# Edge attention of a graph layer: one-hot blocks made on ScalarE from rows of places

**Profile.** The page is one execution under the profiler, slowest core; times in us unless marked ns, Lnnn a source line. Parts: engine busy times, 40 slices in busy tenths (PEclk is TensorE's granted clock), DMA queues, the critical chain, the costliest instruction groups (busy, mean ns, idle before and its releaser), DMA issues. The chain is left out here.

```text
span 9234.8 us, 146190 instructions
## 1 busy us (share of the span) xinstructions
PE 6596.3 (71%) x38037; PEld 4441.2 (48%) x38038; DVE 5932.0 (64%) x10124; ACT 2645.8 (29%) x5520; POOL 4202.9 (46%) x4080
## 2 busy tenths in 40 slices
PE   1278842288886317688667888888888888788595
PEld 1234422277775312266444555555555555455363
DVE  5536641166666668877647888888888888623133
ACT  3004421155553101044312333333333333222121
POOL 4747777677777700000105555555555555200202
PEclk8689975599997559999888999999999999899897
DMA  1200000122222150000035555555555555400222
GB/s 51 59 11 3 3 2 6 43 55 55 55 54 46 31 152 0 0 1 0 12 137 160 168 167 165 166 168 168 165 166 167 167 167 167 114 38 5 105 73 83
DMA packets 583931, 774.49 MB, mean 84 GB/s; under 512 B 205924, under 2 KB 436822, under 8 KB 582094
## 3 DMA queue, kind: packets, MB, share of 16 engines
q0 software_dynamic: 212672, 480.18, 20.1%
q1 hardware_dynamic: 371152, 293.07, 10.8%
HBM read 674.07 MB, written 99.92 MB: 84 GB/s over the span
## 5 line engine op out<-in xcount | busy, mean ns | idle before, releaser
L2643 POOL DMA_INDIRECT kept_XT<-ktable,edge_coli x1248 | 1299.1, 1041 | 1051.3 <-PE edge_pacc L2767 706.7
L1325 POOL DMA_INDIRECT gate_gs<-gate_stable,gate_idx x1056 | 1119.4, 1060 | 356.9 <-issue 336.7
L239 POOL DMA_INDIRECT gate_slots<-places_chunk x1024 | 1052.3, 1028 | 346.3 <-issue 310.4
L2734 PE MATMUL edge_pq<-kept_X,edge_MT 128*128 x3312 | 962.3, 424 | 62.3 <-issue 33.7
L2844 ACT ACTIVATE sums_acc<-edge_pacc x1632 | 638.4, 391 | 1138.4 <-PE edge_pacc L2767 1119.4
L2767 PE MATMUL edge_pacc<-kept_XT,edge_M 128*128 128x264 f32 x2448 | 924.2, 465 | 0.0
L2734 PEld LDWEIGHTS edge_pq<-kept_X,edge_MT 128*128 128x128 f32 x3312 | 508.7, 191 | 481.1 <-issue 473.2
L2766 PE MATMUL edge_pacc<-edge_zb 128*128 128x264 bf16 x1632 | 489.3, 300 | 195.1 <-DVE kept_XT L2963 180.0
L2643 POOL DMA_INDIRECT edge_rest<-ktable,edge_coli x416 | 442.7, 1064 | 314.0 <-PE edge_pacc L2767 198.5
L2900 DVE TENSOR_TENSOR kept_XT<-kept_XT,edge_pep 128x1024 f32<-128x1024 f32 x312 | 381.1, 1222 | 191.4 <-PE edge_pep L2714 172.1
L2907 DVE TENSOR_TENSOR kept_XT<-kept_XT,edge_pq 128x512 f32<-128x512 f32 x622 | 413.0, 685 | 136.9 <-PE edge_pq L2734 118.6
(11 more groups left out here) (608 smaller groups left out, 13250.5 us busy)
## 6 DMA issues: line engine op xcount, KB each, us to landing
edge_attr<-in_edge_attr SPq DMA_DIRECT2D x1664, 32.0 KB
gate_row<-gate_rows SPq DMA_DIRECT2D x134, 256.0 KB
early_experts<-gate_y SPq DMA_DIRECT2D x98, 256.0 KB, 2.2
combine_y<-early_experts SPq DMA_DIRECT2D x28, 896.0 KB, 9.4
edge_mask<-step_mask SPq DMA_DIRECT2D x824, 28.2 KB
kept_XT<-ktable,edge_coli POOLq DMA_INDIRECT x1248
gate_gs<-gate_stable,gate_idx POOLq DMA_INDIRECT x1056
gate_slots<-places_chunk POOLq DMA_INDIRECT x1024, 2.1
```

Of the source, the lines that this page charges most:

```text
L239: nc.gpsimd.indirect_dma_start(places.slots, bass.IndirectOffsetOnAxis(ap=places.chunk[:, c % 3, u, 3:4].bitcast(I32), axis=0), places.chu ...
L1325: nc.gpsimd.indirect_dma_start(gs[:, g[1] % 2, u, :], None, stable, bass.IndirectOffsetOnAxis(ap=idx[:, g[1] % 2, u:u + 1], axis=0)).then_ ...
L2643: nc.gpsimd.indirect_dma_start(kv(g, h)[:, n % HG, H1:], None, ktable, bass.IndirectOffsetOnAxis(ap=coli[:, g[1] % 2, n:n + 1], axis=0)).t ...
L2734: last = nc.tensor.matmul(pq[:, m, j % 2 * D:(j % 2 + 1) * D], MT[:, q % 2, j, :], qf[:, bass.ds(r[0], D)], start=True, stop=True)
```

**Timings so far.**

| what | value |
|---|---|
| time, median of 3 | 9245.0 us (9241.77 to 9257.21) |
| the profiled execution | 9236.45 us, its span 9234.8 us |
| mean granted TensorE clock | 0.882 |
| busy PE, PEld | 6596.3 us (71%), 4441.2 us (48%) |
| busy DVE, ACT, POOL | 5932.0 us (64%), 2645.8 us (29%), 4202.9 us (46%) |
| 5500 to 6000 us (edge attention): PE, DVE, ACT, POOL busy | 439.6, 433.0, 161.5, 280.0 us |
| 5500 to 6000 us: granted clock, DMA share | 0.96, 0.59 |

**Task.**

```python
q = (xn @ Wq + bq).reshape(n, H, DH); k = (xn @ Wk + bk).reshape(n, H, DH); v = (xn @ Wv + bv).reshape(n, H, DH)
ep = ef @ We + be
scores = einsum('ehd,ehd->eh', q[dst], k[src] + ep[:, None, :]) * scale * ew[:, None]
m = segment_max(scores, dst, num_segments=n)
ex = exp(scores - m[dst])
s = segment_sum(ex, dst, num_segments=n)
out = segment_sum((ex / s[dst])[:, :, None] * v[src], dst, num_segments=n)
```

**Change tried.** Both one-hot blocks are made by ScalarE. A new table holds each edge's place in its tile as a row; SyncE loads a step's rows, 16 times 128 bf16 values, broadcast to all partitions, in two halves into one buffer. `space` squares the distance of the row from the partition's number, and `choose` makes MT of it as relu(1 - 2 x); `part` and `one_hot` make M likewise from the columns of places. TensorE's turnings and their PSUM bank are gone; the bank becomes a fourth accumulator (offsets modulo 4 instead of 3), so that an addition waits for one copy less. VectorE's body puts the maxima ahead of a score, and ScalarE's splits the exponentials from the copy of the weights. The core of the diff, without set-up, semaphores and the first steps:

```diff
+                    shows = tab.rows[n:n + 1] if g[0] is None else tab.rows[bass.ds(n, 1)]
+                    for h in range(2):
+                        spaced.hold(sp, after(g, -1), 2 * h + 2)
+                        sp.dma_start(row[:, h], shows[:, h * HG * P:(h + 1) * HG * P].to_broadcast((P, HG * P))).then_inc(shown[h].sem, 16)
                     q_ready.hold(sp, after(g, -2), 8)
                     sp.dma_start(areg[:, b], tab.areg[bass.ds(n * G1, G1) if g[0] is not None else slice(n * G1, n * G1 + G1), :]
                                  .rearrange("(o s) r -> o s r", o=1)).then_inc(aregs.sem(g), 16)
                     scored.hold(sp, after(g, -2), 1)
+                    apart.hold(sp, after(g, -2), 4)
...
-                def turn(g, q):
-                    hot.wait(pe, g, q // 2 + 1)
-                    evacuated.wait(pe, g, q)
-                    for j in range(4):
-                        last = nc.tensor.transpose(pmt[:, j * P:(j + 1) * P], M[:, g[1] % 2, 4 * q + j, :], k.ident[:])
-                    last.then_inc(turned.sem, 1)
-
...
+                            hot.wait(pe, g, n // 4 + 1)
                             weighted.wait(pe, g, n // 4 + 1)
-                        flushed.wait(pe, g, n)
+                        flushed.wait(pe, g, n - 1)
...
-                    turn(m, 2)
-                    add(g, 0, 4)
                     queries(m, 2)
-                    turn(m, 3)
-                    add(g, 4, HG)
+                    add(g, 0, HG + 2)
                     queries(m, 3)
-                    add(g, HG, HG + 4)
+                    add(g, HG + 2, HG + 4)
                     project(n)
-                    turn(n, 0)
                     turn_scores(m)
-                    turn(n, 1)
                     queries(n, 0)
                     neighbours(m)
                     add(g, HG + 4, G1)
-                    queries(n, 1, (0,))
                     turn_back(m)
-                    queries(n, 1, (1,))
+                    queries(n, 1)
                     scale_back(m)
...
+                def space(g, q):
+
+                    if q % 2 == 0:
+                        shown[q // 2].wait(act, g, 16)
+                    chosen.wait(act, g, q)
+                    firsts.wait(act, g, 1 if q else 0)
+                    nc.scalar.activation(far[:], row[:, q // 2, q % 2 * 4 * P:(q % 2 + 1) * 4 * P], ACT.Square, bias=place[:]).then_inc(spaced.sem, 1)
+
+                def choose(g, q):
+                    spaced.wait(act, g, q + 1)
                     q_ready.wait(act, g, 2 * q - 2)
-                    ins = nc.scalar.activation(MT[:, q % 2].rearrange("p j e -> p (j e)"), pmt[:], ACT.Copy)
+                    nc.scalar.activation(MT[:, q % 2].rearrange("p j e -> p (j e)"), far[:], ACT.Relu, bias=one[:], scale=-2.0).then_inc(chosen.sem, 1)
                     if q == 0:
-                        ins.then_inc(firsts.sem, 1)
                         rescaled.wait(act, after(g, -2), 2)
-                        nc.scalar.activation(mt0[:, g[1] % 2:g[1] % 2 + 1], pmt[:, 0:1], ACT.Copy).then_inc(firsts.sem, 1)
-                        firsts.wait(act, g, 2)
-                        act.sem_inc(evacuated.sem, 1)
-                    else:
-                        ins.then_inc(evacuated.sem, 1)
+                        nc.scalar.activation(mt0[:, g[1] % 2:g[1] % 2 + 1], far[:, 0:1], ACT.Relu, bias=one[:], scale=-2.0).then_inc(firsts.sem, 1)
+
+                def part(g, q):
+
+                    if q == 0:
+                        columns.wait(act, g)
+                    hot.wait(act, g, q)
+                    for j in range(4):
+                        last = nc.scalar.activation(off[:, j, :], iota[:], ACT.Square, bias=colf[:, g[1] % 2, 0, 4 * q + j:4 * q + j + 1], scale=-1.0)
+                    last.then_inc(apart.sem, 1)
+
+                def one_hot(g, q):
+                    apart.wait(act, g, q + 1)
+                    added.wait(act, after(g, -2), 4 * q + 4)
+                    nc.scalar.activation(M[:, g[1] % 2, 4 * q:4 * q + 4, :], off[:], ACT.Relu, bias=one[:], scale=-2.0).then_inc(hot.sem, 1)
...
+                def weights(g):
                     p_turned.wait(act, g, 1)
...
-                    evacuate(m, 2)
-                    for j in range(5):
-                        flush(g, j)
-                    evacuate(m, 3)
-                    for j in range(5, HG + 4):
-                        flush(g, j)
-                    evacuate(n, 0)
-                    evacuate(n, 1)
-                    for j in range(HG + 4, G1):
-                        flush(g, j)
+                    choose(m, 3)
+                    part(m, 2)
+                    flush(g, 0)
+                    one_hot(m, 2)
+                    flush(g, 1)
+                    flush(g, 2)
+                    part(m, 3)
+                    flush(g, 3)
+                    one_hot(m, 3)
+                    flush(g, 4)
+                    flush(g, 5)
+                    space(n, 0)
+                    flush(g, 6)
+                    choose(n, 0)
+                    flush(g, 7)
+                    space(n, 1)
+                    flush(g, 8)
+                    flush(g, 9)
+                    part(n, 0)
+                    flush(g, 10)
+                    one_hot(n, 0)
+                    choose(n, 1)
+                    flush(g, 11)
+                    part(n, 1)
+                    space(n, 2)
+                    one_hot(n, 1)
+                    flush(g, 12)
+                    flush(g, 13)
                     exponentials(m)
-
+                    flush(g, 14)
+                    flush(g, 15)
+                    weights(m)
+                    choose(n, 2)
+                    space(n, 3)
...
-                def one_hot(g, h):
-                    b = g[1] % 2
-                    if h == 0:
-                        columns.wait(dve, g)
-                    added.wait(dve, after(g, -2), HG * (h + 1))
-                    nc.vector.tensor_tensor(M[:, b, HG * h:HG * (h + 1), :], iota[:].unsqueeze(1).to_broadcast((P, HG, P)),
-                                            colf[:, b, 0, HG * h:HG * (h + 1)].unsqueeze(2).to_broadcast((P, HG, P)), ALU.is_equal).then_inc(hot.sem, 1)
...
-                    times_query(m, 1)
                     score(m, 1)
-                    bias_keys(m, 2)
-                    times_query(m, 2)
-                    score(m, 2)
-                    bias_keys(m, 3)
-                    times_query(m, 3)
-                    one_hot(n, 0)
-                    score(m, 3)
+                    for q in (2, 3):
+                        bias_keys(m, q)
+                        times_query(m, q)
+                        score(m, q)
                     bias_keys(n, 0)
                     segments(m)
                     times_query(n, 0)
+                    maxima(m)
                     score(n, 0)
-                    maxima(m)
                     bias_keys(n, 1)
-                    one_hot(n, 1)
+                    times_query(n, 1)
```

More of the change, by code:

```diff
@@ L76 @@
 ATOP = ((NT - 1) * D, EB, 0, 0)
-CTOP = (2 * 512, 2 * 512, 2 * 512, (NT - 2) * VP)
+CTOP = (3 * 512, 3 * 512, 3 * 512, (NT - 2) * VP)
 FF = 1024
@@ L2375, in order_phase @@
         df = s.sb("df", [P, JC, P])
+        rowb = s.sb("rowb", [P, JC, P], BF16)
         sf = s.sb("sf", [P, JC, P])
@@ L2402, in _ @@
                 sp.dma_start(tab.creg.rearrange("(c p) r -> p c r", p=P), creg[:]).then_inc(stored, 16)
+                sp.wait_ge(keyed, 2)
+                sp.dma_start(tab.rows.rearrange("g (s e) -> (g s) e", e=P).rearrange("(c p) e -> p c e", p=P), rowb[:]).then_inc(stored, 16)
                 sp.wait_ge(rows, 1)
@@ L2407, in _ @@
                 sp.dma_start(tab.coli, coli[:].rearrange("p g s -> p (g s)")).then_inc(stored, 16)
-                sp.wait_ge(stored, 80)
+                sp.wait_ge(stored, 96)
             @block.gpsimd
@@ L2492, in _ @@
                 c3 = cmp_[:, 0:JC * 16].rearrange("p (c t) -> p c t", t=16)
-                chain(nc.vector.tensor_scalar(first[:, 0:16], thr[:, 0:16], 3.0 / P, None, ALU.mult))
+                chain(nc.vector.tensor_scalar(first[:, 0:16], thr[:, 0:16], 4.0 / P, None, ALU.mult))
                 chain(nc.vector.tensor_tensor(c3, first[:, 0:16].unsqueeze(1).to_broadcast((P, JC, 16)),
@@ L2496, in _ @@
                 chain(nc.vector.tensor_reduce(x, c3, AX.X, ALU.add))
-                chain(nc.vector.scalar_tensor_tensor(x, x, -3.0, t, ALU.mult, ALU.add))
+                chain(nc.vector.scalar_tensor_tensor(x, x, -4.0, t, ALU.mult, ALU.add))
                 chain(nc.vector.memset(ar[:], 0.0))
@@ L2502, in _ @@
                 chain(nc.vector.tensor_scalar(cr[:, :, 0], x, 512.0, None, ALU.mult))
-                chain(nc.vector.tensor_scalar(u, x, 2.0, 3.0, ALU.is_equal, ALU.mult))
+                chain(nc.vector.tensor_scalar(u, x, 3.0, 4.0, ALU.is_equal, ALU.mult))
                 chain(nc.vector.tensor_tensor(u, x, u, ALU.subtract))
```

(136 more changed lines are left out.)

**Estimate beforehand.** SyncE's loop of waits was taken to bound the edge attention: 25 us to the masks' landing, about 7 to the weights' copy, then choice and squaring, about 33 us a step; 3.1 us more over 102 steps gives 9560 us, range 9440 to 9680.

**Outcome.** The kernel now needs 6.2% more time.

| | before | after |
|---|---|---|
| time, median of 4 | 9243.39 us | 9815.95 us |
| ratio, 95% interval | | 1.0618 (1.0606 to 1.0631) |
| span of the profiled execution | 9234.8 us | 9815.5 us |
| mean step of the edge attention | 29.9 us | 35.3 us |
| 6000 to 7000 us: PE, DVE, ACT busy | 881.4, 866.1, 323.3 us | 751.8, 674.3, 527.6 us |

The mean step is the time between the first and the last matmul of the projections, divided by their 103 intervals: 4871.5 to 7952.2 us before, 4877.2 to 8517.5 us after. The two stretches differ by 559.6 us, of the 580.7 us by which the spans differ. The loss lies in this stage, and TensorE and VectorE are both less busy in it, so neither sets the step by its amount of work.

What follows compares the result with a forecast made beforehand.

Steps and rivals of the forecast that it cites:

- The cause: SyncE's in-order queue ends last: its row load waits for the last squaring of the step ahead; slower 0.86.
- last squaring to first attribute load: SyncE: half a row, the register row and its landing, about 3 us, estimated from issues and landings of 2.1 to 2.2 us.
- sixteen attribute loads: SyncE's queue: issuing one step's attribute loads takes 15.3 us, from 15.26 us in the kernel before.
- gap to the masks, masks issued: SyncE's queue after the attribute loads: a gap of 1.1 us, then 3.6 us for the masks.
- last mask issued to first scan: The masks' landing, which the scans need: 2 us.
- first scan to weights copied: From first scan to the weights' copy: 8.2 us before, about 7 us after moved maxima, shorter query wait and two accumulator copies.
- a choice and the last squaring: End of ScalarE's body: some 0.6 us each, if they cost what the eviction of the same size costs.
- ScalarE's instructions on 512 elements: ScalarE's choice and squaring: some 0.6 us each, taken from the eviction of the same size.
- By these engines alone 26.5 us a step, 8900 us: Edge attention: if SyncE's loop hides behind TensorE, the step is 26.5 us, the time about 8900 us; faster 0.10.

**Why the prediction was half right.**

**The cause was right.** The change made the kernel 573 us slower (9243.39 to 9815.95 us). The prediction named why: SyncE, which issues in order, waits at the head of each step's loads for a single row buffer, which ScalarE frees with the last squaring of rows at the end of the step before, and the attributes and masks of the step come behind that wait. Shown from both sides: a wait of that kind alone, put at the head of the loads in the old kernel, cost 386 us (9636.17 against 9250.24 us), and moving the row loads with their waits behind the attribute loads took 561 us off the changed kernel (9815.95 to 9255.03 us). In the changed kernel SyncE waited 284.3 us of 1000 us for that squaring. A second row buffer, which would ease the wait without moving the loads, was not tried. The Trainium skill (DMA: Bandwidth & Descriptors, "Anatomy of one DMA — SWDGE (gpsimd) path") says of DMA engines in general that they do not wait on semaphores: the issuing sequencer does, before dispatch. The trace of SyncE agrees, since the attribute loads, which do not need the buffer, moved from 10 us ahead of the step's rescaling on VectorE (5504.11 against 5514.20) to 4 us behind it (5523.79 against 5520.13).

**The size was wrong: the loop's first term was set too small.** The prediction added up the loop, from the squaring that frees the buffer through loads, masks and scans to the next such squaring, to 33 us a step and 316 us in all, 9560 us with a range of 9440 to 9680 us. The mean step was 35.3 us and the time 9816 us. Its terms, against one step in the trace of the changed kernel (5507 to 5544 us) and the mean of its 71 steps from 5000 to 7500 us:

| term of the loop | predicted | one step | mean of 71 |
|---|---|---|---|
| last squaring to first attribute load | 3 | 4.7 (5519.06 to 5523.79) | 4.5 |
| sixteen attribute loads | 15.3 | 15.3 | 15.2 |
| gap to the masks, masks issued | 1.1 + 3.6 | 1.0 + 3.6 | 1.1 + 3.6 |
| last mask issued to first scan | 2 | 3.6 (5507.36 to 5510.96) | 2.5 |
| first scan to weights copied | 7 | 6.7 (5510.96 to 5517.70) | 6.9 |
| a choice and the last squaring | 1.2 | 1.4 | 1.4 |
| sum | 33.2 | 36.3 | 35.1 |

The term that failed most is the way from the squaring to the first attribute load, 4.5 us in place of 3. The prediction gave the register row, from which SyncE reads the addresses, 2.1 to 2.2 us to land, taken from other transfers; from its issue to the end of SyncE's wait for it were 2.8 us on average. And it put nothing for what comes then, reading the first address and preparing the load, 0.8 us. The masks' landing was short by 0.5 us for the same reason. The missing 2.3 us a step, over 103 steps, are 237 of the 256 us by which the prediction was low; 1.9 us of them are these terms, 0.2 us were rounded off the sum, and the rest lies in steps outside the 71. The slower clock (0.86 in place of 0.96) shows in no term of its own: the stretch from the first scan to the copy of the weights, in which TensorE works, took 6.9 us where 7 was forecast.

**ScalarE's instructions on 512 elements were taken as 0.6 us** from a copy of the same size; with a bias from a column they took 0.72 us. The Trainium skill (ScalarE: Activation LUTs, "What ACT_TABLE_LOAD costs") gives 280 ns plus 0.833 ns an element for that form, which makes 707 ns for 512 (an estimate from that page); the trace agrees with 710 to 720 ns.

**"By these engines alone 26.5 us a step, 8900 us" was about right, but opening the loop does not reach it.** With the rows loaded behind all attribute loads the kernel took 9255 us, no better than the old one: the rows then landed late, and ScalarE, which copies accumulators for TensorE in the same order, waited 2.2 us a step. With the rows between the attribute loads it took 9093 us, with steps of 26.05 and 30.6 us in turn: in every second step ScalarE stopped with nothing to wait for, 3.6 us at one place, while the instruction queue carried 313 packets, not 62. With 24 instructions fewer in that loop, and the places of three of each four columns left out, the mean step was 26.1 us and the time 8870 us. The prediction named neither of these two obstacles.

**What to carry to other kernels.**

A wait put at the head of an in-order queue delays everything behind it, needed or not: before adding a load to a full step, follow who frees its buffer, when, and what stands behind it in the queue, and close the loop with landings measured on those very transfers, and with the work between a landing and its first use. When the wait moves, look where the load lands: of the three places tried here, the best was neither first nor last, but between the others. And an engine that copies for another can pass its own waits on to it, as ScalarE did to TensorE here.

**What was not expected of the hardware.**

From one attribute load (64 rows of 512 bytes) to the next SyncE needs 0.99 us, 15.26 us for sixteen. The issue itself takes 0.47 us of it and the reading of four registers for the address 0.30 us; reading one register in place of four still took 0.26 us.

In the traces ScalarE's loop of two steps has 211 instructions before and 277 after; in the old kernel with added waits it has 275, in the one with shorter code 253. After, the instruction queue carried 313 packets (2.56 MB) in place of 62 (0.51 MB), 4.9 packets more for each of the 51 turns. At 277 instructions, wherever the row loads stood, ScalarE stopped in every turn at the same two places: behind the branch back to the loop's head (2.7 to 3.1 us on average, by kernel) and ahead of the loop's sixth instruction (1.9 to 3.6 us on average); in every turn a packet of the instruction queue starts within the first stop. At 211, 253 and 275 instructions both stops were gone, and so were the packets. In the changed kernel itself these stops lie right behind the squaring that frees the row buffer, in every second step, and so beside the loop through SyncE.

The Trainium skill (Runtime: NRT & Kernel Launch, "Instruction fetch mechanics") describes an instruction memory of two pages of 256 instructions, and a taken branch to outside of them as a stall. By it, a loop of 277 touches a third page only where it begins among the last 20 places of one (an estimate from that page). In ScalarE's program, as the kernels build it, 959 instructions stand ahead of the loop of 277, 901 ahead of that of 275 and 941 ahead of that of 253. If the stop ahead of the sixth instruction marks the edge of a page, the loop of 277 begins five places ahead of that edge and runs over the next one too, while the other two, which begin 58 and 18 places earlier, end before it (an estimate from these places and that page). That fits all the runs, but no run moved the start of a loop alone, so it is not proven.
